# First attention of a vision tower: value bias, value move, router probabilities and router maxima are put elsewhere

**Profile.** One profiled execution on the slowest core, in us unless ns is written; L12 is line 12 of the kernel. 1 busy time (PEld: TensorE's weight loads), 2 busy tenths in 40 slices (PEclk: granted clock), 3 DMA queues, 4 the chain that ended last, 5 costly groups with the idle time before them and its releaser, 6 DMA issues.

```text
span 3371.2 us, 86963 instructions
## 1 busy us (share of the span) xinstructions
PE 2209.4 (66%) x25233; PEld 1709.4 (51%) x25233; DVE 2459.4 (73%) x17722; ACT 1691.5 (50%) x4798; POOL 1732.6 (51%) x4170
## 2 busy tenths in 40 slices
PE   9997788588776646664565665656656656556564
PEld 3444666477766534453344544445444444444443
DVE  0002988657211157777799999999999999999997
ACT  0001333222011145554577777777677776777774
POOL 0001444233278846665455566655666555665554
PEclk9998766688688856665565566666666666666665
DMA  8772222321133311111000000000000000000000
GB/s 343 289 302 83 75 68 70 72 60 57 43 70 70 63 26 33 33 36 28 5 8 7 9 8 7 7 7 9 8 7 7 7 9 8 7 7 7 7 9 7
DMA packets 163834, 166.57 MB, mean 49 GB/s; under 512 B 42949, under 2 KB 148471, under 8 KB 159673
## 3 DMA queue, kind: packets, MB, share of 16 engines
q1 hardware_dynamic: 143393, 146.00, 13.1%
q0 software_dynamic: 17312, 17.92, 2.7%
q10 hardware_dynamic: 3064, 1.86, 0.2%
HBM read 130.51 MB, written 35.18 MB: 49 GB/s over the span
## 4 chain that ended last, share of the span: by engine, by line
DVE 27%; PE 16%; ACT 6%; issue 3%; POOL 0%; DVEq 0%; ACTq 0%; POOLq 0%
PE pr_ps L1497 7%; DVE pr_si L1738 6%; DVE pr_sw L1728 6%; DVE pr_oh_lo L1787 5%; DVE pr_sv L1733 4%; PE pr_ps L1449 4%; PE pr_ps L1506 4%; ACT pr_qs L1560 3%; DVE pr_w_hi L1791 2%; DVE pr_oh_hi L1785 1%; PE pr_ps L1450 1%; ACT pr_fi L1595 1%; DVE pr_w L1789 1%; ACT pr_hln L1547 1%; ACT pr_xT L1555 1%
## 5 line engine op out<-in xcount | busy, mean ns | idle before, releaser
L1497 PE MATMUL pr_ps<-pr_w_hi,pr_oh_lo 128*32 128x8 f16 x16640 | 269.0, 205 | 286.5 <-DVE pr_o L1804 268.5
L1497 PEld LDWEIGHTS pr_ps<-pr_w_hi,pr_oh_lo 128*32 128x32 f16 x16640 | 264.5, 158 | 297.8 <-DVE pr_w_hi L1791 284.3
L1619 ACT ACTIVATE pr_apart<-pr_lo,pr_minus 128x256 f16<-128x256 uint16 x780 | 317.4, 497 | 0.0
L1456 PE MATMUL pr_ps<-of_ident,pr_q 128*128 128x128 f32 x260 | 72.3, 434 | 351.4 <-ACT pr_q L1569 351.4
L148 PE MATMUL em_ps<-em_x,em_w 128*128 128x512 f32 x576 | 254.2, 600 | 7.4 <-DMA em_x<-in_x_main 7.4
L1464 PE MATMUL pr_ps<-pr_kblk,pr_qT 128*128 128x256 f32 x520 | 224.4, 606 | 29.6 <-ACT pr_qT L1575 29.6
L1456 PEld LDWEIGHTS pr_ps<-of_ident,pr_q 128*128 128x128 f32 x260 | 46.5, 217 | 375.9 <-issue 345.4
L1738 DVE FIND_INDEX8 pr_si<-pr_sv,pr_sw 128x8 uint32<-128x64 f32 x1040 | 203.4, 219 | 0.0
L1724 DVE FIND_INDEX8 pr_si<-pr_sv,pr_s 128x8 uint32<-128x64 f32 x1040 | 203.4, 219 | 0.0
L1728 DVE MATCH_REPLACE8 pr_sw<-pr_sv,pr_s 128x64 f32<-128x64 f32 x1040 | 202.4, 203 | 0.0
L186 DVE SCALAR_TENSOR_TENSOR em_tokT<-em_ps,em_bias,em_pos 128x512 f32<-128x512 f32 x16 | 12.0, 751 | 259.9 <-PE em_ps L137 251.9
(11 more groups left out here) (327 smaller groups left out, 7545.5 us busy)
## 6 DMA issues: line engine op xcount, KB each, us to landing
em_x<-in_x_main SPq DMA_DIRECT2D x16, 2560.0 KB, 13.6
em_x<-in_x_main SPq DMA_DIRECT2D x16, 1536.0 KB, 7.0
mx_w_e<-in_w_ffn SPq DMA_DIRECT2D x16, 578.0 KB, 4.0
a_x<-h SPq DMA_DIRECT2D x64, 130.0 KB
a_xr<-h SPq DMA_DIRECT2D x64, 130.0 KB
h<-a_h SPq DMA_DIRECT2D x64, 130.0 KB
em_x<-in_x_main SPq DMA_DIRECT2D x16, 512.0 KB, 3.8
h<-em_tok POOLq DMA_DIRECT2D x16, 260.0 KB, 9.9
```

Of the source, the lines that this page charges most:

```text
L1497: last = nc.tensor.matmul(ps_w[g * 32:(g + 1) * 32, u * HI * SPLIT:(u + 1) * HI * SPLIT], oh_lo[:, :, c], w_hi[:, :, :, c].rearrange("p a ...
L1619: last = nc.scalar.activation(apart[:, e - e0, :], lo[:, :], ACT.Abs, bias=minus[:, e:e + 1])
```

**Old kernel.**

| what | value |
|---|---|
| time, median of 3 runs | 3378.57 us (3376.35 to 3380.63) |
| time of the profiled execution | 3373.19 us |
| its span | 3371.2 us |
| busy in the span | PE 2209.4 (66%), DVE 2459.4 (73%), ACT 1691.5 (50%), POOL 1732.6 (51%) |
| one step of the first attention, 510.83 to 521.07 us | 10.24 us: PE busy 8.54, DVE 8.80, ACT 3.56, POOL 4.62, granted clock 0.67 |
| 340 to 608 us, inside the first attention | 268.00 us: PE busy 220.28, DVE 235.23, ACT 94.89, POOL 125.18, granted clock 0.71 |

**Task.**

```python
# h = tokens, 128 images x 65 x 128
x = layernorm(h)
k, q, v = rotate(x @ Wk + bk), rotate(x @ Wq + bq), x @ Wv + bv
wei = softplus(tril_mask(k @ q.T * C ** -0.5))
h = h + (wei @ v) @ Wp + bp
# next stage, its router only
probs = softmax(layernorm(h) @ gate_w)        # 16 experts
```

**Change tried.** The value product's bias is no longer added when VectorE moves it out of PSUM. ScalarE now copies the product out (512 columns of 65 partitions), behind the row normalisation in its body, and TensorE adds the bias inside the weighted sum: for each image a second product of the same weights with the bias rows is accumulated into the same PSUM region (`bvp` has the bias on all 65 rows, so the sum is wei @ (v + bias)). The last multiplication of the router's softmax goes from VectorE to GpSimd. In VectorE's body the residual and its statistics now come ahead of the router's maxima and their subtraction, and the softmax's sum and reciprocal come behind the other statistics.

```diff
--- before.py
+++ after.py
@@ -247,7 +247,7 @@
         s = ctx.enter_context(semaphores(nc, "a0_", """folded unfolded scaled ready x_in xr_in var1 rstd1 normed x_T x_Tc kq v kq_rot vv_ready sc abs_step exp_step sp_ln
              wei_raw wei_ready out xb_ready h_ready var2 rstd2 xf_ready xf_T xf_Tc logits l_sub l_exp pb_ready
              h_stored xf_stored xfT_stored pb_stored stat1_step stat2_step power1_step power2_step
-             rot_step max_step sum_step"""))
+             rot_step max_step sum_step recip"""))
         rows_in = src.rearrange("(b t) c -> t b c", t=T)
         rows_h = dst.rearrange("(b t) c -> t b c", t=T)
         rows_t = table.rearrange("(b t) c -> t b c", t=T)
@@ -307,6 +307,11 @@
                         nc.gpsimd.tensor_tensor(bat(wei[:, :]), bat(raw[:, :]), per_image(tri[:, :], T, T), ALU.mult).then_inc(s["wei_ready"], 1)
                     if has(i, 0):
                         power_rsqrt(nc, pool, s["power2_step"], s["var2"], i, rstd2[:, :], ln2[:, :], mv2[:, :, 1], mhalf[:, :], eps[:, :], s["rstd2"])
+                    if has(i, -1):
+                        pool.wait_ge(s["recip"], i)
+                        after(pool, s["pb_stored"], 32 * (i - 1))
+                        nc.gpsimd.tensor_tensor(pb[:, :, :], le[:, :, :], ls[:, :].unsqueeze(2).to_broadcast([T, GB, E]),
+                                                ALU.mult).then_inc(s["pb_ready"], 1)
                     if has(i, 3):
                         power_and_shift(nc, pool, s["power1_step"], s["var1"], i + 3, rstd1[:, :], shift1[:, :], ln1[:, :], mv1, mhalf[:, :], eps[:, :], zero[:, :], s["rstd1"])
                     if has(i, 1):
@@ -354,8 +359,10 @@
                         pe.wait_ge(s["wei_ready"], i + 2)
                         after(pe, s["h_ready"], i + 1)
                         for g in range(GB):
-                            last = nc.tensor.matmul(ps_out[:, g * D:(g + 1) * D], wei[:, g * T:(g + 1) * T], vv[:, g, :],
-                                                    start=True, stop=True)
+                            nc.tensor.matmul(ps_out[:, g * D:(g + 1) * D], wei[:, g * T:(g + 1) * T], vv[:, g, :],
+                                             start=True, stop=False)
+                            last = nc.tensor.matmul(ps_out[:, g * D:(g + 1) * D], wei[:, g * T:(g + 1) * T], bvp[:, :],
+                                                    start=False, stop=True)
                         last.then_inc(s["out"], 1)
                     if has(i, 0):
                         pe.wait_ge(s["xf_ready"], i + 1)
@@ -385,6 +392,9 @@
                             last = nc.scalar.activation(xn[:, g, :], x[:, g, :], ACT.Identity, bias=shift1[:, g:g + 1], scale=rstd1[:, g:g + 1])
                         last.then_inc(s["normed"], 1)
                     if has(i, 1):
+                        a.wait_ge(s["v"], i + 2)
+                        after(a, s["out"], i + 1)
+                        nc.scalar.activation(vv[:, :, :].rearrange("p g c -> p (g c)"), ps_v, ACT.Copy).then_inc(s["vv_ready"], 1)
 
                         a.wait_ge(s["sc"], i + 2)
                         nc.scalar.activation(ab[:, :], ps_sc, ACT.Abs).then_inc(s["abs_step"], 1)
@@ -433,40 +443,37 @@
                 def body(i):
                     if has(i, 1):
                         rotate(i + 1)
-                        v.wait_ge(s["v"], i + 2)
-                        after(v, s["out"], i + 1)
-                        nc.vector.tensor_tensor(vv[:, :, :], rows(ps_v), per_image(bvp[:, :], T, D), ALU.add).then_inc(s["vv_ready"], 1)
+                    if has(i, 0):
+
+                        v.wait_ge(s["out"], i + 1)
+                        v.wait_ge(s["xb_ready"], i + 1)
+                        after(v, s["h_stored"], 16 * i)
+                        after(v, s["xf_ready"], i)
+                        nc.vector.tensor_tensor(h[:, :, :], rows(ps_out), xr[:, :, :], ALU.add).then_inc(s["h_ready"], 1)
+                        v.wait_ge(s["h_ready"], i + 1)
+                        row_stats(nc, v, s["stat2_step"], i, gate2[:, :], h, stats2, mv2, s["var2"])
                     if has(i, -1):
                         st = Steps(v, s["max_step"], i - 1)
                         v.wait_ge(s["logits"], i)
+                        after(v, s["pb_ready"], i - 1)
                         lg = ps_l.rearrange("p (g e) -> p g e", g=GB)
                         st.link(nc.vector.tensor_reduce(lm[:, :], lg, AX.X, ALU.max))
                         nc.vector.tensor_tensor(le[:, :, :], lg, lm[:, :].unsqueeze(2).to_broadcast([T, GB, E]),
                                                 ALU.subtract).then_inc(s["l_sub"], 1)
-                    if has(i, 0):
-
-                        v.wait_ge(s["out"], i + 1)
-                        v.wait_ge(s["xb_ready"], i + 1)
-                        after(v, s["h_stored"], 16 * i)
-                        nc.vector.tensor_tensor(h[:, :, :], rows(ps_out), xr[:, :, :], ALU.add).then_inc(s["h_ready"], 1)
-                        v.wait_ge(s["h_ready"], i + 1)
-                        row_stats(nc, v, s["stat2_step"], i, gate2[:, :], h, stats2, mv2, s["var2"])
                     if has(i, 1):
 
                         v.wait_ge(s["sp_ln"], i + 2)
                         after(v, s["wei_ready"], i + 1)
                         nc.vector.scalar_tensor_tensor(raw[:, :], ps_sc, 0.0, ab[:, :], ALU.max, ALU.add).then_inc(s["wei_raw"], 1)
-                    if has(i, -1):
-                        st = Steps(v, s["sum_step"], 2 * (i - 1))
-                        v.wait_ge(s["l_exp"], i)
-                        st.link(nc.vector.tensor_reduce(ls[:, :], le[:, :, :], AX.X, ALU.add))
-                        st.link(nc.vector.reciprocal(ls[:, :], ls[:, :]))
-                        after(v, s["pb_stored"], 32 * (i - 1))
-                        nc.vector.tensor_tensor(pb[:, :, :], le[:, :, :], ls[:, :].unsqueeze(2).to_broadcast([T, GB, E]),
-                                                ALU.mult).then_inc(s["pb_ready"], 1)
                     if has(i, 3):
                         v.wait_ge(s["x_in"], 16 * i + 64)
                         row_stats(nc, v, s["stat1_step"], i + 3, gate1[:, :], x, stats1, mv1, s["var1"])
+                    if has(i, -1):
+                        v.wait_ge(s["l_exp"], i)
+                        after(v, s["pb_ready"], i - 1)
+                        nc.vector.tensor_reduce(ls[:, :], le[:, :, :], AX.X, ALU.add).then_inc(s["sum_step"], 1)
+                        v.wait_ge(s["sum_step"], i)
+                        nc.vector.reciprocal(ls[:, :], ls[:, :]).then_inc(s["recip"], 1)
                     if has(i, 0):
                         v.wait_ge(s["rstd2"], i + 1)
 
```

**Outcome.** Slower: a run takes 0.74% more time than it did.

| what | before | after |
|---|---|---|
| time, median (4 runs each, timed together) | 3377.89 us (3376.35 to 3380.63) | 3404.41 us (3398.61 to 3405.73) |
| time of the profiled execution, its span | 3373.19, 3371.2 us | 3403.49, 3401.7 us |
| ratio after / before | | 1.0074, 95% interval 1.0057 to 1.0092 |
| busy in the span | PE 2209.4, DVE 2459.4, ACT 1691.5, POOL 1732.6 us | PE 2226.4, DVE 2428.8, ACT 1705.2, POOL 1739.3 us |

The changed kernel is slower by 26.5 us. VectorE did become 30.6 us less busy, but that was not where the time was set.

A forecast was written before the change was run, and what follows sets the result against it. The prediction took a ring of TensorE and ScalarE to set the 10.24 us step; 0.9 us of products plus 0.6 us of move, times 32 steps, added 48 us to 3378.6, giving 3426 us, 8 times in 10 between 3396 and 3452.

The forecast's parts named there:

- closed ring of TensorE and ScalarE: First attention: TensorE and ScalarE work in turn, ScalarE's last move starting the next key and query products; step 10.24 us.
- VectorE does not set the pace: First attention: VectorE, though busiest, waits at a step's start for key and query products; relieving it lies off the path.
- The prices of the parts: Per step of the first attention: some 0.9 us for the weighted sum's added products, 0.6 us for ScalarE's values' move.
- VectorE's later maxima cost nothing: Router's maxima in VectorE's body: VectorE has slack, as they release TensorE's transposes about when ScalarE can use them.
- 0.9 + 0.6 = 1.5 us a step, times 32 steps: First attention: added products plus values' move lengthen every step, 48 us in all, on top of 3378.6 us.
- weighted sum at 1.2 GHz: Weighted sum on TensorE: if its added products fell to this clock, a step would cost another 0.9 us.
- key and query products at 2.4 GHz: TensorE: altered rhythm doubles their clock, saving 1.9 us against 1.5 us added; time near 3366 us.

**Why the prediction was right, and what it mis-sized.**

The forecast was 3426 us, slower by 48 us; measured were 3404.41 us against 3377.89 us, slower by 26.5 us.

The main cause of the slowdown is the one that was forecast: the change puts work into a closed ring of TensorE and ScalarE (key and query products, values, weighted sum, transposes, ScalarE's normalisation and softplus and its last move, which releases the next key and query products), and takes off VectorE work that lay outside it. The larger part is the bias products. Without them, with all other parts of the change in place, the first attention took 311.46 us from the first to the last move of transposed rows, against 332.68 us with them and 306.27 us before the change; the whole kernel took 3378.1 us. The smaller part is the values' move on ScalarE: with only that given back to VectorE the stage took 326.17 us and the kernel 3385.21 us, of whose gain of 19.2 us only 6.5 us lie in this stage. The move without the products makes the stage 5.2 us longer than before, the products without the move 19.9 us, both 26.41 us.

Point by point (the stage has 32 steps, and the 31 intervals between their moves of transposed rows are counted):

- "VectorE does not set the pace": right for the 21 later steps (11 to 31), of which the forecast had looked at one and where VectorE waited for TensorE, but not for all. In steps 4 to 10 the kernel before had a clock of 0.83, steps of 9.24 us, and VectorE busy for 94% of them (60.59 of 64.70 us); in the two of them at a clock of 1.00 (8.56 and 8.72 us) TensorE's scores waited for VectorE, 0.92 us in the shorter. Even in steps 4 to 10 the change lost, 1.77 us a step. The Trainium skill, "Perfetto Trace Analysis", section Optimizing Scalar/DVE Operations, says that moving work from VectorE to ScalarE may make sense if VectorE is saturated. The later steps agree with the "if": busy for 86% of them (184.70 of 214.88 us) and waiting for TensorE, VectorE was not the engine to relieve.
- The prices of the parts: right. The bias products cost 0.88 us (0.9 forecast), the move 0.57 us (0.6 forecast), at the places that were named.
- VectorE's later maxima cost nothing: right, but with little room. With the maxima put back in their old place the kernel took 3404.93 us. With the move taken off ScalarE the maxima did hold ScalarE up, by 0.47 us in one step of its trace.
- The step that failed is "0.9 + 0.6 = 1.5 us a step, times 32 steps". The sum priced every step as if the rest of the ring would keep its speed. It did not: in the 21 later steps the granted clock rose from 0.67 to 0.78, so TensorE did 168 matmul records more in nearly the same busy time (180.73 against 179.34 us); key and query products and value products together took 14.8 us less in the stage. Only 0.68 us a step were left, about ScalarE's move in TensorE's idle time. In steps 4 to 10 the clock fell instead, from 0.83 to 0.77, and a step lost 1.77 us, over the sum. The first three steps lost nothing; the mean of all 31 steps was 0.85 us. The forecast named the clock as what the size hangs on, but had only its two extremes (weighted sum at 1.2 GHz; key and query products at 2.4 GHz), not a share between them. The direction follows from its mechanism. That the time came as near as it did is in part luck, as the early steps lost more than the sum and the later ones less.

That the clock is part of the step's length is shown by adding work: small products that nobody reads, put into TensorE's waits, raised the clock to 0.85 in the kernel before and made it 20 us faster (3353.71 against 3373.77 us), and did the same for the changed kernel (3382.19 us, clock 0.90). The Trainium skill, "TensorE: Matmul & The Clock Gate", section What's actually happening, says that the throttled state is the default and that activity releases it; these two runs agree. With both clocks high the change still costs 28.5 us, some 9 us of it the delay that the added products themselves cause (an estimate). So a kind clock is not what the change lacks. Nor would a steady clock of 1.00 give the full 48 us as a loss, as far as the few steps at 1.00 show: 9.51 us a step in the changed kernel with the added products, against 8.56 and 8.72 us in the kernel before. The likely reason is that at this clock the kernel before waits for VectorE, which the change relieves; no run held both kernels at 1.00 to show it.

What stays open is why the kernel before falls from 0.83 to 0.67 in mid-stage, and why a longer ring comes out at a higher share, with TensorE busy for less of the time (83% before, 79% after in the later steps). No run here explains it.

**What to carry to other kernels.**

Before work is moved off the engine with the highest busy share, follow one step around: if that engine waits for another at the start of a step, relief there buys nothing, and each product or copy added on the ring that it waits for is paid. Look at a step of each clock, as the answer can change with it: in the steps at 0.67 VectorE waited for TensorE, in those at 1.00 TensorE waited for VectorE. An engine can be idle for 6.6 us of a step and still have no room where the work is put: ScalarE's move stands in its only gapless stretch; put behind its last instruction of the step it might fall into that idleness, which was not tried. And where TensorE's clock is not steady, price the added work at both levels and expect part of it to come back or to be added, since the same products change their price with the rhythm of the step.

**What the runs showed of the hardware that was not expected.**

- Useless products in TensorE's waits made a kernel faster by 20 us.
- The step of the kernel before settled at 10.24 us; the changed kernel without its bias products has a longer wait in the ring and less work, and its later steps also average 10.24 us, at a clock of 0.74 instead of 0.67.
- GpSimd and VectorE got into each other's way. The addition of the rotated keys on VectorE, two operands in SBUF, now meets GpSimd's addition of the output bias, and took 528 ns in the mean instead of 435 ns. On the timeline of the changed kernel:

```profile
488.51 1.26 POOL L319 TENSOR_TENSOR a_xr<-a_xr,of_bp_rows 65x512 f32<-65x512 f32 x1
...
489.50 0.56 DVE L440 TENSOR_TENSOR a_kT<-a_r 128x260 f32<-128x260 f32 x1
```

GpSimd's ends at 489.77 us, VectorE's 0.29 us behind it. The Trainium skill, "SBUF — State Buffer", section Summary: rules for kernel authors, says that a VectorE operation with two SBUF inputs and a GpSimd operation that reads SBUF block each other, the second to issue waiting for the first; the rows agree in that the later one took longer. So do the other steps of the changed kernel: the 18 of these additions on VectorE that overlapped GpSimd's took 0.43 to 0.96 us and ended 0.28 to 0.33 us behind it, and the 14 that did not took 0.43 us each. In the step shown it cost the ring nothing, since the scores started later, at 491.66 us.
- The router's probabilities took 292 ns in the mean on GpSimd, against 452 ns on VectorE. GpSimd is not the faster of the two for it: on VectorE 30 of the 32 overlapped GpSimd's mask, took 0.46 to 0.48 us and ended 0.07 to 0.09 us behind it, and the two that did not took 0.22 us.
